# Loading the first sequence ahead of the big matrices, with the set-up work of VectorE behind the first layer norm

**Profiler page.** One profiled execution on the slowest core, in us unless ns is written; L12 is line 12 of the kernel. 1 busy time (PEld: TensorE's weight loads), 2 busy tenths in 40 slices (PEclk: granted clock), 3 DMA queues, 4 the chain that ended last, 5 costly groups with the idle time before them and its releaser, 6 DMA issues.

```text
span 639.5 us, 12646 instructions
## 1 busy us (share of the span) xinstructions
PE 489.0 (76%) x4745; PEld 299.4 (47%) x4745; DVE 450.4 (70%) x1395; ACT 265.6 (42%) x450; POOL 171.9 (27%) x277
## 2 busy tenths in 40 slices
PE   0688989899988888878888778786867815746787
PEld 0547766556534344444456435453443503323455
DVE  1444436767877757675529369978999899999933
ACT  0123232264676667655774744342522103313321
POOL 0100033113532223332222532252424112222120
PEclk9958888699999899998989959667867657568689
DMA  8250014303443444241340551044121300000000
GB/s 338 59 166 1 1 35 106 58 3 100 106 102 95 101 101 100 75 108 42 79 101 3 149 131 24 2 108 91 53 51 34 75 1 2 2 0 2 1 9 17
DMA packets 42105, 42.12 MB, mean 66 GB/s; under 512 B 3747, under 2 KB 38970, under 8 KB 39614
## 3 DMA queue, kind: packets, MB, share of 16 engines
q1 hardware_dynamic: 41326, 36.66, 24.2%
q10 hardware_dynamic: 720, 4.66, 1.8%
HBM read 24.68 MB, written 16.26 MB: 64 GB/s over the span
## 4 chain that ended last, share of the span: by engine, by line
PE 44%; DVE 38%; ACT 7%; DMA 4%; issue 4%; POOL 1%; SPq 1%; POOLq 0%; ACTq 0%; DVEq 0%
PE single L785 7%; DVE rowmax L1212 7%; DVE s L1247 6%; DVE m L1240 5%; DVE s L1265 5%; PE single L569 5%; DVE m L1260 5%; PE pair L669 4%; ACT PT L991 4%; PE pair L868 3%; PE pair L681 3%; PE pair L851 2%; PE pair L724 2%; PE pair L738 2%; DMA row_vectors<-in_rows 2%
## 5 line engine op out<-in xcount | busy, mean ns | idle before, releaser
L991 ACT ACTIVATE PT<-pair 128x1024 f32<-128x1024 f32 x136 | 137.1, 1024 | 85.9 <-PE pair L840 66.4
L1212 DVE TENSOR_REDUCE rowmax<-pair 128x4 f32<-128x1024 f32 x96 | 113.1, 1219 | 34.5 <-PE pair L724 34.1
L785 PE MATMUL single<-PT,V 128*9 128x256 f32 x1024 | 75.3, 414 | 7.4 <-ACT PT L991 6.1
L1372 POOL TENSOR_SCALAR mask<-s 128x1024 bf16<-128x1024 f32 x32 | 33.5, 1048 | 115.1 <-DVE s L1265 96.5
L1316 POOL TENSOR_TENSOR rstd<-ve,minus_half 128x2 f32<-128x2 f32 x36 | 25.6, 712 | 104.5 <-DVE ve L1073 103.7
L1240 DVE MAX8 m<-pair 128x8 f32<-128x256 f32 x128 | 45.3, 416 | 10.8 <-PE pair L820 10.5
L559 PE MATMUL single<-ident,natural 128*128 128x128 f32 x112 | 25.7, 314 | 35.4 <-DVE natural L1083 30.8
L1247 DVE MATCH_REPLACE8 s<-m,pair 128x256 f32<-128x256 f32 x128 | 51.5, 414 | 0.0
L1265 DVE MATCH_REPLACE8 s<-m,s 128x256 f32<-128x256 f32 x128 | 50.9, 408 | 0.0
L1260 DVE MAX8 m<-s 128x8 f32<-128x256 f32 x128 | 44.7, 410 | 0.0
L903 ACT CAST negmax<-single 16x256 bf16<-16x256 f32 (+1 forms) x48 | 17.1, 356 | 60.5 <-PE single L770 60.5
(11 more groups left out here) (161 smaller groups left out, 932.7 us busy)
## 6 DMA issues: line engine op xcount, KB each, us to landing
arena<-parts_scratch SPq DMA_DIRECT2D x40, 384.0 KB, 5.3
parts_scratch<-arena SPq DMA_DIRECT2D x40, 192.0 KB, 2.3
parts_scratch<-arena SPq DMA_DIRECT2D x40, 128.0 KB, 1.9
parts_scratch<-arena SPq DMA_DIRECT2D x40, 64.0 KB, 1.7
weights<-in_mats ACTq DMA_DIRECT2D x1, 1664.0 KB, 7.5
weights<-in_mats ACTq DMA_DIRECT2D x1, 1412.5 KB, 10.5
weights<-in_mats SPq DMA_DIRECT2D x1, 1280.0 KB, 6.3
gates<-gates_scratch SPq DMA_DIRECT2D x4, 320.0 KB, 7.3
```

The source lines that it names most:

```text
L785: mm = pe.matmul(single(out_key)[VQ * c:VQ * c + VC, 0:T], V[s][:, k * H + h, :], PT[e][:, c % 2, k, :], start=(k == 0), stop=(k == NT - 1 ...
L991: nc.scalar.activation(PT[e][:, :, :, :].rearrange("p a b t -> p a (b t)"), pair(key)[:, :, :], ACT.Exp, scale=SCALE).then_inc(pair_done(k ...
L1212: nc.vector.tensor_reduce(maxima_of(s, a, j // n)[:, :, :, j % n].rearrange("q t p -> q p t"), pair(key)[:, :, :].rearrange("q p (t k) -> ...
```

**Old kernel.**

| what | before |
|---|---|
| median of 3 runs | 640.38 us (632.48 to 648.41) |
| profiled execution, its own time | 641.39 us |
| its span | 639.5 us |
| mean granted TensorE clock, share of full speed | 0.84 |
| PE matmul busy | 489.0 us (76%) |
| DVE busy | 450.4 us (70%) |
| ACT busy | 265.6 us (42%) |
| POOL busy | 171.9 us (27%) |
| chain that ended last, by engine | PE 44%, DVE 38%, ACT 7%, DMA 4%, issue 4% |

**Reference program.**

```python
def reference(x, cond, ctx, ...):          # x, ctx: 4 x 256 x 128; cond: 4 x 128
    # L0: layer norm, one attention over ctx, a router, 3 experts, a gate
    combined = concatenate([nx, evidence, broadcast(cond)])
    ...
    x = x + sigmoid(g) * (routed @ out_w + out_b)
    # L1: cross attention (16 heads of 8); norms of x and ctx scaled and shifted by silu(cond) @ Wss + bss
    x = x + (softmax(q k^T / sqrt(8)) v) @ Wp + bp
    # L2: m = silu(cond) @ ada_w + ada_b; self attention, cross attention, gelu MLP
    ...
    # L3: m = silu(cond) @ w_ada + b_ada; shifted window attention (64 keys),
    #     cross attention over the 16 largest scores of 256, swiglu MLP
    top_s, top_i = top_k(scores, 16)
    ...
    return x
```

**Patch.** SyncE issues x of sequence 0, the identity and the context of sequence 0 first, and then the conditions, the bias rows and the other sequences; the columns go to ScalarE's queue behind `early`. ScalarE waits for x and the context of sequence 0 before it issues `mod` and `l0`. On VectorE the three set-up parts become steps of sequence 0 (`conds`, `idents`, `rows`) in VectorE's order, behind its first layer norm. TensorE waits for the cast identity only at the first `maxT` of each sequence's first attention. All strings of `ORDERS` and `HOMES` are new: the order of the sequences on every engine and the buffers of the tiles differ through the whole kernel. Of the strings only the first and last lines of two are shown.

```diff
-    steps = norm(LN_L0) + [("l0_qkv",)] + [("products",)] * (s == 0)
+    steps = norm(LN_L0) + [("conds",), ("idents",), ("rows",)] * (s == 0) + [("l0_qkv",)] + [("products",)] * (s == 0)
...
-DVE_STEPS = {"stats", "apply", "products", "l0_scores", "l0_normalise", "l0_router", "l0_router_norm", "l0_hidden", "l0_experts",
+DVE_STEPS = {"conds", "idents", "rows", "stats", "apply", "products", "l0_scores", "l0_normalise", "l0_router", "l0_router_norm", "l0_hidden", "l0_experts",
...
     "pe":
-        "00121000201010001012100101012231020011312212110030300000203201032003000120011200031011212021310110313010222032"
...
-        "33222133313232322212331333223322233222323322232",
+        "01021212022121222211122121230012022010013103022123121032223202332220021221220220221332102113213210331222030031"
...
+        "03033333300033300333033003000330303003300303303",
...
     "dve":
-        "00121233000001111000022122101001011122120000332030003213311122211130130003222233232221000011000103233223233331"
...
-        "3323101002031030300002002123211310101110320313132102201101113333223333123131231322231323312222133323222332232",
+        "01021320300122122110222211122212000010010131222023302222333301010113213220233113100000002222122221131333333230"
...
+        "02023233132121213233202022111311310212120132013013132211110003101310100313103133303300330303030023030030330033"
+        "03",
...
             load_x(0)
+            sp.dma_start(ident[:, :], ins["ident"]).then_inc(ident_loaded, 16)
+            load_context(0)
             sp.dma_start(cond_all[:, :], ins["cond_all"]).then_inc(conds_loaded, 16)
-            sp.dma_start(ident[:, :], ins["ident"]).then_inc(ident_loaded, 16)
-            sp.dma_start(cols[:, :], ins["cols"]).then_inc(cols_loaded, 16)
             sp.dma_start(rowf[0][:, :], ins["rows"]).then_inc(rows_loaded, 16)
-            load_context(0)
...
             def max_turn(s, a, g):
                 key = (s, "maxT", a, g)
+                if a == A_L1:
+                    pe.wait_ge(ident_cast, 1)
...
-            pe.wait_ge(const_set, CONSTS + IDENTS)
+            pe.wait_ge(const_set, CONSTS)
...
-            load_matrices("early", "mod", "l0")
+            load_matrices("early")
+            act.dma_start(cols[:, :], ins["cols"]).then_inc(cols_loaded, 16)
+            act.wait_ge(S["x_loaded"][0], 16)
+            act.wait_ge(S["c_loaded"][0], 32)
+            load_matrices("mod", "l0")
             act.wait_ge(conds_loaded, 16)
             nc.scalar.activation(tanh_all[:, :], cond_all[:, :], ACT.Tanh, scale=0.5).then_inc(tanh_all_done, 1)
...
+            def conditions(s):
+                dve.wait_ge(conds_loaded, 16)
+                dve.wait_ge(tanh_all_done, 1)
+                nc.vector.scalar_tensor_tensor(out=silu_all[:, :], in0=tanh_all[:, :], scalar=1.0, in1=cond_all[:, :],
+                                               op0=ALU.add, op1=ALU.mult).then_inc(silu_all_step, 1)
+                dve.wait_ge(silu_all_step, 1)
+                nc.vector.tensor_scalar(silu_all[:, :], silu_all[:, :], 0.5, None, ALU.mult).then_inc(silu_all_step, 1)
+                for i in range(B):
+                    nc.vector.tensor_copy(condB[i][:, :], cond_all[:, i:i + 1].to_broadcast([128, 128])).then_inc(silu_all_step, 1)
+
+            def identity_cast(s):
+                dve.wait_ge(ident_loaded, 16)
+                nc.vector.tensor_copy(identb[:, :], ident[:, :]).then_inc(ident_cast, 1)
+
+            def rows_split(s):
+                dve.wait_ge(rows_loaded, 16)
+                split_rows(0, 0)
+
             nc.vector.memset(onesb[:, :], 1.0).then_inc(const_set, 1)
             nc.vector.memset(twosb[:, :], 2.0).then_inc(const_set, 1)
             for e in range(NONE_):
                 nc.vector.memset(SINGLE[e][:, :], 0.0).then_inc(psum_zeroed, 1)
-            dve.wait_ge(conds_loaded, 16)
-            dve.wait_ge(tanh_all_done, 1)
-            nc.vector.scalar_tensor_tensor(out=silu_all[:, :], in0=tanh_all[:, :], scalar=1.0, in1=cond_all[:, :],
-                                           op0=ALU.add, op1=ALU.mult).then_inc(silu_all_step, 1)
-            dve.wait_ge(silu_all_step, 1)
-            nc.vector.tensor_scalar(silu_all[:, :], silu_all[:, :], 0.5, None, ALU.mult).then_inc(silu_all_step, 1)
-            dve.wait_ge(ident_loaded, 16)
-            nc.vector.tensor_copy(identb[:, :], ident[:, :]).then_inc(const_set, 1)
-            for s in range(B):
-                nc.vector.tensor_copy(condB[s][:, :], cond_all[:, s:s + 1].to_broadcast([128, 128])).then_inc(silu_all_step, 1)
-            dve.wait_ge(rows_loaded, 16)
-            split_rows(0, 0)
             follow(dve_order, dict(
+                conds=conditions, idents=identity_cast, rows=rows_split,
```

More of the change, by code:

```diff
@@ L163 @@
-        "33222133313232322212331333223322233222323322232",
+        "01021212022121222211122121230012022010013103022123121032223202332220021221220220221332102113213210331222030031"
+        "11310000111011100121221200122220210100322221322213223210022002333302032233033011232210130333311111330331112322"
+        "23111122212233113011002012210001222120222021233113230020020203300002300230311230333021133320111131233331110310"
+        "30131132111112231212010012032131020000120002302310030100023120023333030003333133323330233031120211223110103132"
@@ L164 @@
+        "20213132223122112232033200002112223201103301123020323230111331311232020011313111320011111313100110011133001003"
+        "03033333300033300333033003000330303003300303303",
     "act":
-        "00121002010100100121010112320200113212112330230032003000200000130222301131101003311112111313222312220222221212"
-        "00102000000032002032330133311333303300131113111121331322122122202222200020101002100030002033322303301133310330"
-        "30131123111111122132301322200222102102220320112102033033333333212123313111301230300120011223230032002000003202"
@@ L168 @@
-        "1332013331131100333112121111311313313223221331233222333332232232223322",
+        "01021212221212212211221130020220101030031311323033022222222022022332012332223311113011111110011002010002221222"
+        "22221102200032023303323220333330133031113111121331111231220122222222121120002000300020002033330233321323333110"
+        "31010311111112131221232131200020010001002012002300333333333303301321121101302201332212211322330020222201030123"
+        "0323311313122000113311311111101011300030333300330033330030003303030033",
@@ L169 @@
     "dve":
-        "00121233000001111000022122101001011122120000332030003213311122211130130003222233232221000011000103233223233331"
-        "11101111000223223323222000101000011332332323323000101111111000222232232233010111331331210322032303022121000301"
-        "3323101002031030300002002123211310101110320313132102201101113333223333123131231322231323312222133323222332232",
+        "01021320300122122110222211122212000010010131222023302222333301010113213220233113100000002222122221131333333230"
@@ L173 @@
+        "22200101111111322223323222000010010101333322232333112202110111100333232100110100000121312323233330300012222102"
+        "02023233132121213233202022111311310212120132013013132211110003101310100313103133303300330303030023030030330033"
+        "03",
     "pool":
-        "01230120000011111030012222211000023322333010111233322211000002323330100111132230222111000002322303330113120101"
-        "13300022112220003211002033110103330000223113221201110331213332210111333233321312332232332221332232",
+        "01232122022211112132200000123322123033100221311133220222100012332233011011132322102221010003322133300101221113"
@@ L176 @@
+        "22233012221002202300121232311130332022113131121200131300013331110001310033013333003303030023003303",
     "sp":
-        "00001111001222210000232333010111323221210000232333001113132222110002020333033111130000121222020211103133303132"
-        "2221313323013323232132",
+        "22221112120000122213203330221113132222100010233233010111331222120000223333001112312223121020002111313030321331"
+        "0100033331030130330203",
 }
@@ L181 @@
     "pair":
-        "00220222012122102120100122102101212101210012012021102020120120102120121210102102010212012102102121021201021001"
-        "01201102120201201201210201201021020021002121010010210021202000210120120201201201210211001202102102002012020122"
-        "1021001202001002011211201010210221120212121201200220121110000020020202210220012201220221001000101",
+        "00202111210102012010201210011020012102201201201210210210121021201201210210120120120120120201202102102120110210"
+        "12010210201201201201201201202010120122102100201011021022112012010210012101001201200121010210101221010210202100"
+        "1210201001210201202111202020120021012021210102201221120111201211212010020221102101101010101100101",
     "single":
-        "00101101010100101011101010101010100011011001010011010111100110101001011011011010011011001101010011001010101011"
```

(18 more changed lines are left out.)

**Outcome.** Change in run time: +2.2%.

| what | before | after |
|---|---|---|
| median | 638.08 us (630.19 to 648.41, 20 runs) | 659.0 us (646.65 to 668.5, 20 runs) |
| ratio, 95% interval | | 1.0221 [1.0178, 1.0263] |
| profiled execution, its span | 641.39 us, 639.5 us | 652.77 us, 650.8 us |
| DVE busy | 450.4 us | 450.2 us |
| PE matmul busy | 489.0 us | 490.0 us |

The kernel became slower by 2.2%; the interval, 1.8 to 2.6%, leaves open whether it is over 2%.

What follows compares the result with a forecast made beforehand. The prediction took the start to be bound by waits through bias rows, first layer norm and modulation products, with VectorE working in order. Its sum: 640.4 - 9.5 (earlier products) - 0.9 (new orders) = 630 us, range 615 to 643 us.

Steps and rivals of the forecast that it cites:

- the intended gain: At the kernel's start: modulation products begin earlier, taken as 9.5 us and kept if the late top-16 stage is fed equally well.
- The products start 8 to 11 us earlier: Modulation products at the kernel's start, 26.17 us before: claimed to begin 8 to 11 us earlier, taken as 9.5 us.
- The forecast start of the products, 15 to 18 us: Modulation products wait for the 1664 KB group and the split, spread bias rows: claimed to start at 15 to 18 us.
- the new orders are neutral, or 0.9 us better: Rest of the kernel, feeding the late top-16 stage: new orders claimed to change nothing or gain 0.9 us.
- The way to a slower kernel: Top-16 work comes later as sequence 0 ends last with sequence 3, idling VectorE 23 us more: 654 us; slower chance 0.06.
- 46 free us: VectorE's free time in 300 to 480 us, 46 us; the slower case idles VectorE for another half of it, 23 us.

**Why the prediction was wrong.**

**The measured outcome has two causes of about the same size, and the intended gain is not there to pay for them.** Put into the kernel before without anything else, the new strings make it slower by 1.2% (ratio 1.0118 [1.0035, 1.0200]); of these, the orders of the sequences and the buffers were not parted. The other cause is a block on VectorE: statistics of x that lands late stand ahead of the split of the bias rows. Put alone into a kernel that has the new start and the old strings, it costs 7.1 us (646.17 against 639.05 us, 1.1%); taken alone out of the changed kernel, it brings the ratio to the kernel before from 1.0221 to 1.0123. The new start alone, with neither, is worth nothing (ratio 0.9997 [0.9954, 1.0039]). The two costs together, 1.2% and 1.0 to 1.1%, agree with the measured 2.2%. The size of the block is less sure than this sounds: with the block alone, the ratio to the kernel before was 1.0195 [1.0078, 1.0312].

**"The products start 8 to 11 us earlier" failed; they start 7.1 us later, at 33.25 instead of 26.17 us.** The forecast followed x of sequence 0 and the bias rows as if VectorE were free between them. The first half held: x was used at 4.00 us (forecast 4 to 5 us), and the first turn (transpose on TensorE) was at 8.54 us (forecast 7 us, before 19.65 us). But the new string of VectorE, which stands in the diff, puts the statistics of sequences 2 and 3 ahead of the row split. Their x had no priority: it was now in the queues with the big matrices, and x of sequence 3, issued at 6.49 us, landed at 22.93 us. An engine that works in order made the rows wait for data that the rows do not need. With only the head of that string put in another order, the products began at 23.95 us, and the kernel took 646.86 us.

**The forecast start of the products, 15 to 18 us, was too early even without the block.** The term that was too small is the landing of the spread bias rows behind the loads. With the old strings and the new start, the rows were split by 10.2 us and the products still began only at 24.25 us, when the last spread bias row landed; that DMA took 7.77 us, and 1.79 us where the loads were over. The early loads are one volume that the queues must move, and the change does not make it smaller. By windows of 5 us (us, busy us of PE, PEld, DVE, ACT and POOL, granted clock, DMA share, GB/s), kernel before:

```profile
0.00:5.00 5.00, 0.00 (x0) 0.00 (x0) 1.38 (x4) 1.28 (x1) 0.55 (x9) 1.00 0.67 223
5.00:10.00 5.00, 0.00 (x0) 0.00 (x0) 0.33 (x2) 0.21 (x1) 0.00 (x0) 1.00 0.97 396
10.00:15.00 5.00, 0.00 (x0) 0.00 (x0) 0.77 (x5) 0.00 (x0) 0.00 (x0) 1.00 1.01 398
15.00:20.00 5.00, 0.35 (x2) 0.29 (x2) 3.18 (x16) 0.00 (x0) 0.71 (x1) 1.00 0.93 252
20.00:25.00 5.00, 3.74 (x11) 2.33 (x10) 3.61 (x19) 1.82 (x4) 2.15 (x3) 1.00 0.01 2
```

And the kernel with the new start and the old strings:

```profile
0.00:5.00 5.00, 0.00 (x0) 0.00 (x0) 2.21 (x9) 0.00 (x0) 0.55 (x9) 1.00 0.53 145
5.00:10.00 5.00, 2.15 (x6) 1.46 (x6) 2.58 (x15) 1.94 (x3) 0.70 (x1) 1.00 0.88 267
10.00:15.00 5.00, 0.55 (x2) 0.00 (x0) 1.02 (x6) 0.59 (x1) 0.70 (x1) 1.00 0.98 362
15.00:20.00 5.00, 2.82 (x8) 1.75 (x8) 2.02 (x9) 1.13 (x2) 0.71 (x1) 1.00 1.01 401
20.00:25.00 5.00, 1.29 (x6) 0.78 (x4) 1.51 (x7) 0.59 (x1) 0.69 (x1) 1.00 0.30 96
```

In the first 10 us 5 x (223 + 396) = 3,095 KB were moved before and 5 x (145 + 267) = 2,060 KB with the matrices held back: 1 MB less, by estimate 2.6 us at the 400 GB/s that the queues then run at. By 25 us both have moved the same, 5 x (223 + 396 + 398 + 252 + 2) = 5 x (145 + 267 + 362 + 401 + 96) = 6,355 KB, but with the new start 480 KB of it came after 20 us. Holding `mod` and `l0` back for x and the context bought x of sequence 0 early and put the end of the loads later. The page "DMA: Bandwidth & Descriptors" of the Trainium skill, section "Queues, rings and completion order", says that each DMA engine consumes the descriptors of a ring in order, though a later one may finish first. The trace agrees with the order: with the new start and the old strings the small row transfers, issued from 10.24 us on, behind x of sequence 3 (issued at 6.47 us, used at 22.31 us), had landed only at 24.01 us.

**That the new orders are neutral, or 0.9 us better, failed, and no reason had been given for it.** They cost 5 to 9 us of VectorE idle time at the same start, one execution each and so to about 3 us. VectorE's busy time is 449 to 451 us in every kernel, so this is lost time. Where it lies, the traces show in part: with the old start, the new strings let the first sequence enter the top-16 stage about 5 us earlier (369.8 against 374.9 us with the old start), with 6.1 us of VectorE work on the other sequences not yet done, and need 274.7 us from there to the end, where the old ones need 264.65 us. Of these 10.1 us, 6.1 are work that was only moved. VectorE's idle time from that step on is 34 to 37 us with the new strings there and 29 to 31 us with the old ones; the rest of the loss, 1 to 4 us, lies ahead of it. The two halves of a set of strings belong together: spliced at that step, old strings behind new ones or the reverse, they gave single waits of 16 to 21 us at the seam, and kernels of 658 to 667 us. Which pair of steps in the new strings makes the longer waits is open, and it was not tried. Open too is the part of TensorE's clock: the executions with new strings had a mean granted clock of 0.818 (after, 20 runs) and 0.819 (new strings only, 4 runs), the old ones 0.846 (before, 13 runs) and 0.851 (new start only, 10 runs); whether that is the cause of some of the waits or goes along with them, no run tells. In the top-16 stage of the profiled executions of the unspliced kernels, at least, the clock was about the same: 0.67 to 0.72 with the new strings, 0.69 to 0.71 with the old.

**The way to a slower kernel was priced at 654 us, for the top-16 stage fed worse by the new interleaving, and was given 6 in 100.** The measured median is 659.0 us, but that the two are near is luck. In its general form, that the new interleaving idles VectorE, it came true. Its terms did not: the start that it took to be 9.5 us earlier was 7.1 us later, and of the 23 us in the top-16 stage none is seen in the kernel after. In 300 to 480 us, the stretch whose 46 free us it halved, VectorE was busy for 134.16 us and so idle for 45.8 us, against 45.6 us before (columns as above):

```profile
300.00:480.00 180.00, 138.62 (x2015) 83.99 (x2007) 134.16 (x448) 86.62 (x139) 59.43 (x99) 0.81 0.33 72
```

Between VectorE's first and last top-16 step it was idle for 9.9 us, against 10.8 us before. It lost 8.4 us ahead of that stage and 4.0 us behind it, and the second is hardly more than that last stretch moves between executions (some 3 us).

**What to carry to other kernels.**

On an engine that works strictly in order, go through its first steps and name for each the transfer that it needs: one early step on late data stops all behind it, and here that was 7.1 us for the statistics of three sequences that had time. When loads are reordered, sum the bytes first: if the queues are full until the step that counts, putting one tile first puts another last, and queue time left idle at the beginning was not made good here. A new order of the whole kernel is a change of its own, of the size of the change that it comes with, and should be timed without it: here it cost 1.2% by itself.

**What was not expected of the hardware.**

The same 28 small products (128 x 4) ran at two speeds. Kernel before (duration ns min/median/max, first and last start us):

```profile
L586 PE MATMUL pair<-silu_all,weights x28: 169/252/356, 26.0 to 28.9; 128*128 128x4 f32 x28
L589 PE MATMUL pair<-cond_all,weights x14: 354/354/355, 29.2 to 31.9; 128*128 128x4 f32 x14
```

The kernel with the new start and the old strings:

```profile
L584 PE MATMUL pair<-silu_all,weights x28: 347/354/354, 24.2 to 30.0; 128*128 128x4 f32 x28
```

In the kernel before, the granted clock was 1.00 from 25.54 us on and fell to 0.50, which is 1.2 GHz, at 28.95 us, while PE was busy from 25 to 35 us without a gap, most of it with these products; at 0.50 one took 354 ns. With the new start all 28 took 347 to 354 ns from the beginning, after 3.7 us in which PE waited for the rows, while the granted clock of 25 to 35 us reads 1.00. That 1.00 is no measurement. The clock's record in that trace begins only at 37.62 us, at 1.00 (in the kernel before at 25.54 us), and a stretch ahead of it is counted as 1.00, in every window and mean of this document. The larger products of the first layer show the speed in such a stretch, kernel before and then new start with old strings:

```profile
L609 PE MATMUL single<-cT,weights x4: 379/507/634, 22.2 to 25.8; 128*128 128x256 f32 x4
L607 PE MATMUL single<-cT,weights x4: 634/634/634, 9.5 to 19.9; 128*128 128x256 f32 x4
```

They took 634 ns, and 379 ns only behind the rise at 25.54 us. So in both kernels TensorE began at half speed; in the kernel before the rise came just ahead of the 28 products, and with the new start only behind them. Why it came later there, no run parts. The page "TensorE: Matmul & The Clock Gate" of the Trainium skill, section "Part 1: The HAM clock gate", warns that the recorded clock events can be unreliable. No run here shows a wrong event, only a stretch without any. The half speed is why the 1.9 us that the earlier rows gave were lost again: the products and what follows them in their group took 12.4 us (24.25 to 36.61) instead of 9.4 us (26.17 to 35.55).
